# One denominator product for two attention branches, behind the key projection

**Profiler page.** How to read it: one execution, slowest core, us unless ns; L and a number is a source line. 1 busy time by engine, 2 the same in 40 slices (tenths; PEclk the granted TensorE clock), 3 DMA queues, 4 the chain that set the end, 5 groups by cost and what they waited for, 6 DMA issues and landing times.

```text
span 1462.0 us, 41229 instructions
## 1 busy us (share of the span) xinstructions
PE 1326.3 (91%) x12036; PEld 1038.0 (71%) x12036; DVE 1166.6 (80%) x4254; ACT 911.6 (62%) x2429; POOL 781.1 (53%) x1209
## 2 busy tenths in 40 slices
PE   5767899779999999999999999999999999999997
PEld 4555788457777777777777777777777777777775
DVE  5875644478988888888888888888888888888883
ACT  6873355456666666666666666666666666666664
POOL 3774002245665655565555555656565656565653
PEclk8998999899999999999999999999999999999999
DMA  9564222231010101010101010101010100000000
GB/s 257 168 194 126 61 76 81 82 94 42 7 47 6 44 5 44 6 42 6 42 8 41 8 41 8 41 8 41 15 34 18 32 22 27 24 25 27 22 20 4
DMA packets 108256, 69.32 MB, mean 47 GB/s; under 512 B 31488, under 2 KB 99072, under 8 KB 108128
## 3 DMA queue, kind: packets, MB, share of 16 engines
q1 hardware_dynamic: 104032, 59.62, 14.8%
q0 software_dynamic: 4096, 8.40, 2.0%
HBM read 39.92 MB, written 27.66 MB: 46 GB/s over the span
## 4 chain that ended last, share of the span: by engine, by line
PE 36%; DVE 23%; ACT 11%; issue 10%; DVEq 1%; SPq 0%; POOL 0%; DMA 0%; ACTq 0%; POOLq 0%
PE av L1442 6%; PE pj L1289 6%; DVE kw L1740 5%; DVE qt L1735 5%; ACT qt L1615 5%; PE sc L1415 4%; PE dn L1442 4%; DVE junk L1773 3%; PE mx L1365 3%; PE mx L1458 2%; DVE kwb L1730 2%; DVE qb L1730 2%; PE sc L1416 2%; PE mx L1370 2%; PE sc L1423 2%
## 5 line engine op out<-in xcount | busy, mean ns | idle before, releaser
L1935 POOL TENSOR_SCALAR_AFFINE_SELECT prob<-prob 128x256 f32<-128x256 f32 x512 | 226.7, 466 | 388.0 <-ACT prob L1620 388.0
L1773 DVE CUSTOM_DVE_ANT_0 junk<-mx,const 128x128 bf16<-128x128 f32 (+1 forms) x1024 | 303.3, 352 | 15.7 <-PE mx L1366 15.0
L1620 ACT ACTIVATE prob<-sc 128x384 f32<-128x384 f32 x512 | 234.9, 484 | 121.5 <-PE sc L1416 118.5
L1615 ACT COPY qt<-mx 32x256 f32<-32x256 f32 x256 | 92.6, 362 | 184.3 <-PE mx L1401 179.6
L1415 PE MATMUL sc<-qt,k 128*128 128x256 f32 x512 | 164.6, 403 | 16.1 <-ACT prob L1620 14.4
L1415 PE MATMUL sc<-qt,kw 128*128 128x256 f32 x512 | 156.7, 388 | 0.0
L1927 POOL TENSOR_TENSOR tok_k<-rcos_k,rsin_k 128x256 f32<-128x256 f32 x128 | 118.2, 944 | 41.5 <-DVE rsin_k L1716 41.5
L1735 DVE COPY qt<-pj 32x256 f32<-32x256 f32 x256 | 107.9, 422 | 13.8 <-PE pj L1295 5.9
L1810 DVE SCALAR_TENSOR_TENSOR o<-mx,gcur,rden 128x256 f32<-128x256 f32 x64 | 30.9, 484 | 107.1 <-ACT rden L1598 55.4
L1740 DVE COPY kw<-pj 32x256 f32<-32x256 f32 x256 | 107.9, 422 | 8.0
L1442 PE MATMUL dn<-prob,const 128*32 128x256 f32 (+1 forms) x2048 | 111.3, 332 | 0.2 <-POOL prob L1935 0.2
(11 more groups left out here) (255 smaller groups left out, 3508.6 us busy)
## 6 DMA issues: line engine op xcount, KB each, us to landing
xin<-xs_d SPq DMA_DIRECT2D x71, 64.0 KB, 1.8
ys_d<-ty SPq DMA_DIRECT2D x71, 64.0 KB, 1.7
xt_d<-xhl SPq DMA_DIRECT2D x16, 256.0 KB, 2.9
nt_d<-nhl SPq DMA_DIRECT2D x16, 256.0 KB, 3.1
a_nt<-nt_d SPq DMA_DIRECT2D x16, 256.0 KB, 2.7
a_nk<-nt_d SPq DMA_DIRECT2D x16, 256.0 KB, 2.6
a_xt<-xt_d SPq DMA_DIRECT2D x16, 256.0 KB, 2.7
vc<-vs_d SPq DMA_DIRECT2D x256, 4.0 KB
```

Source lines behind the costliest of these rows:

```text
L1615: nc.scalar.copy(qt[g % 2][D:P, i, :], mx[0][i * 32:(i + 1) * 32, 0:T]).then_inc(s["mrow"], 1)
L1620: nc.scalar.activation(prob[g % 2][:, i, j, :], sc[:, j, 0:TQ], ACT.Exp, scale=SCALE).then_inc(s["exp_done"], 1)
L1773: nc.vector.tensor_tensor_reduce(out=junk[:, n, 0:width], in0=bank[:, at:at + width], in1=cst("mask")[:, T - width:T], scale=1.0, scalar=- ...
L1935: ins = nc.gpsimd.affine_select(out=at[j], in_=at[j], compare_op=ALU.is_ge, fill=0.0, base=0, pattern=[[0, 2], [1, P]], channel_multiplier=-1)
```

**Old kernel.**

| what | value |
| --- | --- |
| median of 3 runs | 1464.2 us (1462.03 to 1464.71) |
| profiled execution | 1464.3 us |
| its span in the trace | 1462.0 us |
| TensorE matmul busy | 1326.3 us, 91% |
| TensorE weight load busy | 1038.0 us, 71% |
| VectorE busy | 1166.6 us, 80% |
| ScalarE busy | 911.6 us, 62% |
| GpSimd busy | 781.1 us, 53% |
| chain that ended last | PE 36%, VectorE 23%, ScalarE 11%, issue 10% |

**Task.**

```python
def _attn(q, k, v, causal):
    s = jnp.einsum('bhqd,bhkd->bhqk', q, k) * scale
    if causal:
        s = jnp.where(mask, s, jnp.finfo(s.dtype).min)
    return jnp.einsum('bhqk,bhkd->bhqd', jax.nn.softmax(s, axis=-1), v)
...
a1 = _attn(q, k1, v1, causal=True)
a2 = _attn(q, ks, vs, causal=False)
a3 = _attn(q, kw, vw, causal=True)
out = g[:, 0] * a1 + g[:, 1] * a2 + g[:, 2] * a3
```

**Change tried.** Both branches' denominators of one head and key tile become one matmul, over a right side of two pieces of `prob` (2 x 256 or 2 x 128 columns) into both halves of `dn`. It stands behind the key projection, where the second denominator stood. The place of the first denominator is taken by the first numerator.

```diff
-                def weigh(b, g, j, what):
+                def weigh(b, g, j):
                     st, par = step(b, g), g % 2
-                    if what:
-                        pe.wait_ge(s["n13"], st * 2 + 2)
-                    else:
-                        pe.wait_ge(s["log13"], st + 1)
+                    pe.wait_ge(s["n13"], st * 2 + 2)
                     v = vw[par] if j else v1[g]
                     for kt in range(NT):
                         for i in range(HG):
-                            if kt == 0 and j == 0 and not what:
+                            if kt == 0 and j == 0:
                                 pe.wait_ge(s["masked"], st * 4 + i + 1)
-                            left = v[:, kt, i * VH:(i + 1) * VH] if what else cst("ones")
-                            dst = (av if what else dn)[i * VH:(i + 1) * VH, j, kt * P:T]
                             right = prob[par][:, i, j, 0:T] if kt == 0 else prob[par][:, i, j, T:TQ]
-                            last = nc.tensor.matmul(dst, left, right, start=(kt == 0), stop=(kt == NT - 1))
+                            last = nc.tensor.matmul(av[i * VH:(i + 1) * VH, j, kt * P:T], v[:, kt, i * VH:(i + 1) * VH], right,
+                                                    start=(kt == 0), stop=(kt == NT - 1))
                     return last
+                def denominators(b, g):
+                    st, par = step(b, g), g % 2
+                    pe.wait_ge(s["log13"], st + 1)
+                    for kt in range(NT):
+                        for i in range(HG):
+                            right = prob[par][:, i, :, 0:T] if kt == 0 else prob[par][:, i, :, T:TQ]
+                            last = nc.tensor.matmul(dn[i * VH:(i + 1) * VH, :, kt * P:T], cst("ones"), right, start=(kt == 0), stop=(kt == NT - 1))
+                    last.then_inc(s["av_ps"], 1)
...
-                        weigh(b, g, 0, False)
+                        weigh(b, g, 0)
                         if prep:
                             rough(*n, 5)
-                        weigh(b, g, 0, True)
-                        weigh(b, g, 1, True)
+                        weigh(b, g, 1)
                         if prep:
                             rough(*n, 6)
                         if ahead:
                             kw_project(*m)
-                        weigh(b, g, 1, False).then_inc(s["av_ps"], 1)
+                        denominators(b, g)
```

**Outcome.** Run time went up by 1.8%.

The changed kernel took 1490.38 us, the median of 6 runs (1483.74 to 1498.39), against 1464.45 us before: a ratio of 1.0181, 95% interval 1.0136 to 1.0226. The profiled execution took 1498.39 us.

What follows compares the result with a forecast made beforehand. TensorE's order from the fifth rough product to the transposes was taken to bound each step. +0.08 us ahead of it and -0.02 us inside gave +0.06 us, times 64 about +4 us: 1468 us, range 1459 to 1474 us.

Steps and rivals of the forecast that it cites:

- the stretch from rough product 5 to the transposes of the maxima: In each attention step: TensorE's chain there ends last and sets the step, 2.23 us of it numerators and denominator before.
- The merged product at 1.42 us: Denominators behind the key projection: merged, they cost what a pair of groups costs, estimated 1.42 us against 1.44 us measured back to back.
- -0.02 us as forecast: Inside TensorE's stretch up to the transposes: numerators and denominators fall from 2.23 to 2.21 us, 0.02 us won a step.
- the first numerator in its new place takes 0.79 us: Ahead of rough product 5: after VectorE's read the numerator takes 0.79 us, delaying that product 0.06 to 0.12 us, taken as 0.08.
- the sign (slower): Whole kernel: net +0.06 us a step, about +4 us; chance of slower 0.48.
- the cause that was forecast: Ahead of rough product 5: the first numerator must wait for VectorE's read of the old numerators, costing 0.08 us a step.
- The multiplication by 64: Over the attention's 64 steps: each pays the same +0.06 us, together about +4 us.
- The opposite case: Merged denominators: streaming without gaps in 1.30 us or less, net gain 0.06 to 0.08 us a step, about 1460 us; faster 0.19.

**Why the prediction was wrong, and where it was right.**

Forecast was 1468 us, 4 us slower; measured were 1490.38 us. About 20 us come from the change itself: the attention took 1139.7 us in the trace, against 1120.7 us before. The rest lies in a part ahead of the attention that the change does not touch, and that took 15 us longer in the profiled execution of the changed kernel. With the denominators moved but not merged, in the same order, the first transposes of the maxima came at 318.0 us, against 331.3 us in the changed kernel and 316.7 us before, so these runs do not show it to be an effect of the new order. Why it happens is open; in the stretch from 60 to 100 us the granted clock was 0.83 of full against 1.00.

**The main cause.** In the loop, TensorE's four waits for masks, one a head, come with register instructions in TensorE's queue, and the change put them behind a wait that really blocks. In the kernel before, three register instructions of 0.03 us ran from 1006.55 to 1006.81, ahead of the first denominator, whose weight loads began at 1006.95 and took 0.59 us. In the changed kernel the first numerator stands in that place, and it needs VectorE's read of the old numerators, which ends at 1016.11. The first register instruction carries that wait and starts at 1016.16; the other two come between the loads of the first heads, which start 0.11 us apart. The masks were not late, as the last had been written at 1015.91. The loads start 0.13 us after the read instead of 0.05 us, and take 0.81 us, where they take 0.59 us in the first sequence, which stands unrolled and has none of these instructions there. Behind this group comes rough product 5, a product for the next step's row maxima. It starts 0.39 us after VectorE has released it, and the step grows by 0.38 us.

Three runs hold this together. With the four waits replaced by one wait for all masks, written ahead of the wait for VectorE, no register instruction stood between the loads, they took 0.62 us, the attention took 1124.7 us and the kernel 1468.79 us. With the denominators moved but not merged the attention took 1138.7 us and the kernel 1483.53 us, nearly as with both. With only the wait for VectorE put ahead of the first denominator in the kernel before, nothing moved or merged, the denominator's weight loads took 0.81 us instead of 0.59 us, the loop steps inside the body grew by 0.39 us and the kernel took 1489.38 us.

**What the traces bear out.** How late rough product 5 starts is read against the end of VectorE's second maximum of that stretch plus 0.06 us, the gap in the kernel before (1007.77 + 0.08, then 1007.91). The last row is the kernel before with the wait for VectorE put early, the row above it the changed kernel with one wait for all masks:

| kernel, step | released at | starts at | late | step grew by |
| --- | --- | --- | --- | --- |
| changed, unrolled | 382.64 + 0.08 + 0.06 | 382.88 | 0.10 us | 0.10 us |
| changed, loop | 1016.72 + 0.08 + 0.06 | 1017.25 | 0.39 us | 0.38 us |
| changed, one mask wait ahead, loop | 1011.07 + 0.08 + 0.06 | 1011.40 | 0.19 us | 0.18 us |
| before with the early wait, loop | 1023.08 + 0.08 + 0.06 | 1023.61 | 0.39 us | 0.39 us |

**Point by point.**

- That the stretch from rough product 5 to the transposes of the maxima, which open the next step, sets the step, TensorE's order ending last: right for the steps inside the loop's body. With the denominators taken out of it altogether, merged and ahead of rough product 5, those steps fell by up to 0.28 us.
- The merged product at 1.42 us, by the price of a pair of groups back to back: 1.43 us measured, and 1.44 us for the same columns in two products. The stretch changed by -0.02 us as forecast (3.92 us from 1017.25 to the transposes, against 3.94 us). The Trainium skill, "TensorEngine Tiling (Array Packing)", Key Properties, says that different tiles of the array can load weights and multiply in parallel. The trace agrees: in the unrolled sequence 16 weight loads of 0.11 us each take 0.59 us together. That this is why halving the count saved only 0.01 us is argued, not shown.
- That the first numerator in its new place takes 0.79 us, like any group of 16, so that rough product 5 starts 0.06 to 0.12 us later: this is the step that failed. It holds in the unrolled sequence (0.10 us). In the loop it was 0.39 us: the group held rough product 5 for 1.01 us and started 0.13 us after the read. The price of 0.79 us was read from groups in front of which no wait blocked, and the four mask waits that move into the new group, behind the wait for VectorE, were given no price. So the sign (slower) came out right, but the cause that was forecast makes only 0.10 of the 0.38 us.
- The multiplication by 64, all steps alike: the step at the loop's turn grew by 0.11 us, not 0.38 us, though its new group is the slowest, with four register instructions instead of three (loads of 0.91 to 0.97 us, rough product 5 late by 0.49 to 0.55 us). In the kernel before, VectorE's wait at the turn bounds that step: its product for the selected branch starts 4.37 us after the transposes on average, against 3.06 us in the next steps of the body, and the step is longer by the same 1.31 us (18.57 against 17.26 us). In the changed kernel VectorE is free 1.56 us after the transposes, not 2.18 us, and that product starts after 3.69 us. So a sequence in the loop pays 0.11 + 0.38 + 0.38 + 0.39 = 1.26 us, and 14 of them 17.6 of the 19 us.
- The opposite case, a wide product that streams without gaps and gains 0.06 to 0.08 us a step, did not occur.

The Trainium skill, "Perfetto Trace Analysis", Sequencer Loop, says that a sequencer reads its instructions in turn, pushes engine instructions into a queue, where they wait for semaphores, and executes control instructions itself. The trace agrees: in the loop three register instructions stand between the wait for VectorE and the last head's first load, and with no wait ahead that blocks they are through before the loads begin. A register instruction takes 0.03 us of the 0.11 us between two heads; what fills the other 0.08 us is open.

**What to carry to other kernels.**

Before a group of products is moved behind a wait that blocks, count the waits inside the group: in a loop they were free here only while the engine ran ahead, and cost 0.11 us a head once the first of them was held. Gather the waits that do not block into one, where the data allow; here that took 15 us off the attention. Putting the wait that blocks last as well is borne out only by the loop's group 0, where the first load carried it (0.05 us from read to loads, against 0.12 us); in the other groups the trace did not keep the order of the program. A timeline that leaves out register instructions hides this cost; the trace has them under the line of the waits. Read such prices from steps inside the loop and from unrolled ones separately, and look at the step with the loop's turn by itself, since another engine can bound it.

**What the runs showed of the hardware.**

- Four waits for semaphores that had been raised cost about 0.22 us inside a group of 16 weight loads in a loop (0.81 against 0.59 us), with three register instructions just ahead of the loads and between them, and 0.32 to 0.38 us in the loop's first group, with four. They cost nothing in an unrolled step, and nothing in a loop where no wait ahead of them blocked.
- A group of weight loads started 0.05 us after VectorE's read had ended where the first load carried the wait for it, and 0.12 to 0.13 us after where an instruction of its own, ahead of the loads, did.
- VectorE was idle for 2.04 to 2.51 us at each of the loop's 13 turns, in the traces of all six kernels. In the kernel before that bounds the step; with TensorE's stretch shortened by 0.75 us that step did not shrink, it grew by 1.11 us.
- Halving the number of 32-column matmuls at the same columns, 32 instructions to 16, moved the group's time by 0.01 us (1.44 to 1.43 us).
- The two profiled executions of the kernel before and the changed one differ by 15 us ahead of the attention, with the granted clock at 1.00 and 0.83 in the stretch from 60 to 100 us.
